# TensorE's filler products left out at the entries of four stages of a two-layer Perceiver kernel

## The chip, the cores and the metric

The kernel runs on one core of a Trainium2 chip. Its time is device microseconds of one launch, taken as the median of several runs. TensorE (PE in the profile) has a clock with two levels here, 2.4 GHz (a granted clock of 1.0) and 1.2 GHz (0.5); the profile records which was granted.

## The reference, cut to what matters

`x` is (2, 128, 256) in float32, the context is (2, 2048, 256). Six layers are added to `x` one after the other, each on a layer norm of `x`:

```python
x = x + _L0_xattn_ref(_layernorm(x), ctx_2048, Wq, Wk, Wv)        # 32 heads of 8, context of 2048
x = x + _L0_attn_ref(_layernorm(x), ...)                          # 16 heads of 128, causal
x = x + _L0_ffn_ref(_layernorm(x), w1, w3, w2)                    # ternary weights, 682 hidden
x = x + _L1_xattn_ref(_layernorm(x), ctx_2048, ...)               # decayed sum of the context, two norms
x = x + _L1_attn_ref(_layernorm(x), ...)                          # phases: sin, cos, running sums, 32 heads
x = x + _L1_ffn_ref(_layernorm(x), gate_w, ...)                   # 16 experts of 176, top 4, one shared of 704
```

The next layer norm needs the sum of the whole layer before it. So at each entry TensorE ends one layer's last products, VectorE adds them to `x` and takes the norm with two short steps on ScalarE, and TensorE then turns the normed tile and goes on.

## The kernel before, in words

One program per engine, its order written out by hand, with semaphores between the engines. The 256 rows are two batches (`b` = 0, 1) of 128 rows, one tile each. The stages follow each other: cross attention over the context (until about 180 us), self attention (about 180 to 257), feed-forward (to 270), the summary of the second layer, which is computed by VectorE, ScalarE and GpSimd alone at this point (to 276), the phase stage (to 336) and the experts (to the end).

`keep_warm(n, bank)` (line 377) issues `n` products of a tile of ones with itself, 128x256 in float16, into a PSUM bank whose content nobody reads (its matmul is line 381). They have no wait of their own and stand in TensorE's order where they are called. The table `WARM` (line 200) gives their number per stage entry, by the number of the stage's layer norm: 0 is the cross attention, 1 the self attention, 2 the feed-forward, 5 the phase stage, 6 the experts. The calls:

- self attention, line 436, inside `tensor_attention`: two value products of batch 0 are issued (`value_half`, line 416), then a wait for `heads_taken`, then 14 filler products, then the wait for `xa_low` (VectorE's line 365) and a third value product. `turn_xa` (line 408) turns batch 1, and the loop over heads begins (line 451).
- feed-forward, line 717: 19 filler products, then the two batches are turned (line 721) and the hidden products follow (line 729).
- phase stage, line 878: 58 filler products, then batch 0 is turned (line 883), and the convolution's products follow (line 894), with batch 1 turned after six of them; then the queries' products (line 901).
- experts, line 386 in `ln_transpose`: 24 filler products, then both batches are turned (line 391), VectorE copies (line 333), the router's products (line 1185) and the experts' products (line 1225) follow. ScalarE loads a function table (line 1269), applies the first gates (line 1275) and prepares weights (line 1251) for GpSimd (line 1257).

Further calls in the cross attention (`WARM[0]` = 20 at the start, and six of 4 or 6 products) stay as they are.

Of the kernel before, what the change touches and what calls it, by code (L numbers as in the profile page):

```python
# [53 lines left out]
def build_program(nc, io):  # L54
    ctx = ExitStack()
    with ctx:
        sems = {}

        def sem(name):
            if name not in sems:  # L60
                sems[name] = ctx.enter_context(nc.semaphore(name))
            return sems[name]
# [134 lines left out]
        LN_OF = {"xattn": 0, "attn": 1, "ffn": 2, "summary": 3, "summary2": 4, "phase": 5, "moe": 6}  # L197
        CHAIN = (("summary", 0), ("summary2", 0), ("summary", 1), ("phase", 0), ("summary2", 1), ("phase", 1))

        WARM = {0: 20, 1: 14, 2: 19, 5: 58, 6: 24}  # L200


        @block.sync
# [173 lines left out]
        def keep_warm(n, bank):  # L377

            o = ones[:].bitcast(F16)
            for _ in range(n):  # L380
                nc.tensor.matmul(ps[:, bank, 0:256], o[:, 0:P], o, start=True, stop=True)  # L381

        def ln_transpose(pe, k, bank):

            if k != LN_OF["xattn"]:
                keep_warm(WARM[k], 0)
            for b in range(B):
# [23 lines left out]
        def tensor_attention(pe):  # L411
# [23 lines left out]
            pe.wait_ge(sem("heads_taken"), 1)  # L435
            keep_warm(WARM[LN_OF["attn"]], 7)
            pe.wait_ge(sem("xa_low"), 1)
# [277 lines left out]
        def tensor_ffn(pe):  # L715
            T = nc.tensor
            keep_warm(WARM[LN_OF["ffn"]], 0)
            for b in range(B):
# [157 lines left out]
        def tensor_phase(pe):  # L876
            T = nc.tensor
            keep_warm(WARM[LN_OF["phase"]], 0)

# [809 lines left out]
        def _(pe):  # L1689
# [73 lines left out]
            pe.wait_ge(sem("ones_set"), 1)  # L1763
            keep_warm(WARM[LN_OF["xattn"]], 0)
            pe.wait_ge(sem("x_loaded"), 32)
# [142 lines left out]
```

## Time and profile before

| | us |
|---|---|
| median of 3 runs | 418.57 (418.25 to 418.73) |
| the profiled execution's own time | 418.47 |
| its span | 416.7 |
| PE busy | 390.9 (94%) |
| DVE (VectorE) busy | 303.2 (73%) |
| ACT (ScalarE) busy | 264.6 (64%) |
| POOL (GpSimd) busy | 208.4 (50%) |
| mean granted clock | 0.992 |

The profiled execution took 1.8 us more than its span; that part lies outside the recorded instructions. Times in the profile count from the span's start. A line of the timeline gives the start, the time over which a group of like instructions ran, engine, line, operation, tiles, count, and in brackets the idle time before it with what ended it. Ends of matmuls are modelled, so that neighbouring groups can overlap by a few tenths of a microsecond.

### The profile page before, as it was taken

How to read it: one execution, taken by the hardware profiler on the slowest of the kernel's cores; microseconds unless marked ns; L12 is line 12 of the kernel's file. 1: busy time of each engine (PE TensorE's matmuls, PEld its weight loads, DVE VectorE, ACT ScalarE, POOL GpSimd, SP SyncE). 2: the span in 40 equal slices, each digit the busy share in tenths (PEclk: the TensorE clock that was granted, in tenths of full speed). 3: DMA queues.
4: the chain of work that ended last, by engine and by line, in shares of the span. 5: the costliest groups of instructions: out<-in, count | busy, mean ns of one | idle time of the engine just before them, and what ended most of it. 6: DMA issues, size and time to landing. Idle time of an engine off the chain costs nothing.

```text
span 416.7 us, 14345 instructions
## 1 busy us (share of the span) xinstructions
PE 390.9 (94%) x6017; PEld 326.3 (78%) x6017; DVE 303.2 (73%) x687; ACT 264.6 (64%) x543; POOL 208.4 (50%) x259
## 2 busy tenths in 40 slices
PE   6979999999999999889999999999889998999997
PEld 4656667777667777669999897878778887989995
DVE  6788989997888887767999976778997658222220
ACT  3457878888888888976544543724999235544441
POOL 2468757765567775105654430610598536445530
PEclk8989999999999999999999999999999999999999
DMA  4097651542321100280000017210000670000000
GB/s 161 6 336 223 206 165 49 180 129 75 96 78 42 31 28 3 105 327 4 2 2 1 2 43 304 63 78 1 1 2 3 238 324 0 2 2 2 0 2 25
DMA packets 10833, 34.78 MB, mean 83 GB/s; under 512 B 2193, under 2 KB 7313, under 8 KB 8977
## 3 DMA queue, kind: packets, MB, share of 16 engines
q1 hardware_dynamic: 10480, 33.08, 23.2%
q8 instruction: 48, 0.79, 0.8%
q10 hardware_dynamic: 288, 0.79, 0.5%
q14 instruction: 17, 0.13, 0.1%
HBM read 33.60 MB, written 0.26 MB: 81 GB/s over the span
## 4 chain that ended last, share of the span: by engine, by line
PE 62%; DVE 22%; POOL 6%; issue 5%; ACT 3%; DMA 1%; SPq 0%; DVEq 0%; POOLq 0%; ACTq 0%
PE ps L1748 10%; PE ps L1225 8%; PE ps L1703 8%; PE ps L1211 6%; PE ps L1735 4%; PE ps L1718 3%; PE ps L953 3%; PE ps L935 2%; PE ps L451 2%; PE ps L894 2%; PE ps L901 2%; PE ps L512 2%; PE ps L1199 1%; DVE sb_big L1454 1%; PE ps L381 1%
## 5 line engine op out<-in xcount | busy, mean ns | idle before, releaser
L1669 ACT ACTIVATE sb_arena<-ps 128x1024 f32<-128x1024 f32 x128 | 123.4, 1019 | 22.2 <-PE ps L1735 21.5
L1748 PE MATMUL ps<-sb_arena 128*25 128x128 f32 (+1 forms) x2048 | 69.0, 274 | 0.3 <-ACT sb_arena L1669 0.3
L1748 PEld LDWEIGHTS ps<-sb_arena 128*25 128x25 f32 (+1 forms) x2048 | 50.4, 97 | 7.6 <-ACT sb_arena L1669 0.7
L1703 PE MATMUL ps<-sb_halves 128*128 128x512 f32 x192 | 54.4, 419 | 1.7 <-DVE sb_arena L1473 1.0
L1257 POOL TENSOR_TENSOR sb_halves<-sb_big,sb_halves 128x704 fp32r<-128x704 f32 x20 | 33.7, 1689 | 38.7 <-ACT sb_halves L1251 38.7
L1323 DVE SCALAR_TENSOR_TENSOR sb_arena<-ps,sb_w_q,sb_arena 128x176 f32<-128x176 f32 x40 | 15.9, 401 | 42.7 <-ACT sb_arena L1275 42.5
L1703 PEld LDWEIGHTS ps<-sb_halves 128*128 128x128 f32 x192 | 34.5, 192 | 14.4 <-issue 6.2
L1225 PE MATMUL ps<-sb_halves 128*128 128x352 f32 x240 | 42.9, 332 | 2.0 <-POOL sb_halves L1257 2.0
L1563 POOL TENSOR_TENSOR sb_big<-sb_arena 128x256 f32<-128x256 f32 x31 | 19.0, 614 | 49.2 <-DVE sb_arena L1434 49.2
L541 POOL TENSOR_TENSOR sb_halves<-sb_big,sb_halves 128x256 fp32r<-128x256 f32 x28 | 21.0, 771 | 43.9 <-ACT sb_halves L525 43.9
L1225 PEld LDWEIGHTS ps<-sb_halves 128*128 128x128 f32 x240 | 39.1, 189 | 3.3 <-DVE sb_arena L1323 1.7
L1151 POOL TENSOR_TENSOR sb_mid<-sb_mid 128x512 f32<-128x512 f32 x16 | 22.0, 1377 | 22.6 <-DVE sb_mid L1051 22.4
L1275 ACT ACTIVATE sb_arena<-ps 128x176 f32<-128x176 f32 x40 | 12.6, 318 | 32.4 <-PE ps L1225 32.4
L1735 PEld LDWEIGHTS ps<-sb_w_ri,sb_arena 32*128 32x128 f16 x1024 | 15.1, 93 | 17.7 <-issue 13.5
L1735 PE MATMUL ps<-sb_w_ri,sb_arena 32*128 32x128 f16 x1024 | 26.1, 218 | 2.4 <-ACT sb_arena L1669 1.3
L451 PE MATMUL ps<-sb_halves 128*128 128x256 f32 x192 | 27.6, 293 | 0.6 <-DVE sb_halves L359 0.6
L1211 PE MATMUL ps<-sb_mid,sb_arena 128*128 128x256 f32 (+1 forms) x112 | 26.9, 382 | 0.0
L1473 DVE COPY sb_arena<-ps 128x1024 f16<-128x1024 f16 x32 | 22.0, 688 | 5.5 <-PE ps L1718 4.6
L451 PEld LDWEIGHTS ps<-sb_halves 128*128 128x128 f32 x192 | 24.6, 190 | 1.5 <-issue 0.8
L1454 DVE TENSOR_TENSOR sb_big<-sb_arena 128x256 f32<-128x256 f32 x32 | 23.1, 723 | 3.6 <-ACT sb_arena L1661 3.3
L602 ACT ACTIVATE sb_arena<-sb_arena 128x128 f32<-128x128 f32 x32 | 12.6, 396 | 20.4 <-DVE sb_arena L670 20.4
L1585 POOL TENSOR_TENSOR sb_uacc<-sb_uacc,sb_gprod 128x256 f32<-128x256 f32 x30 | 23.7, 791 | 2.4
(240 smaller groups left out, 848.3 us busy)
## 6 DMA issues: line engine op xcount, KB each, us to landing
sb_arena<-in_ctx SPq DMA_DIRECT2D x32, 128.0 KB, 2.4
sb_mid<-in_w_down SPq DMA_DIRECT2D x1, 3584.0 KB, 12.6
sb_big<-in_w_gu SPq DMA_DIRECT2D x1, 3520.0 KB, 11.9
sb_mid<-in_w_ffn SPq DMA_DIRECT2D x3, 768.0 KB, 4.4
sb_big<-in_w_gu SPq DMA_DIRECT2D x1, 2112.0 KB, 7.6
sb_big<-in_w_q SPq DMA_DIRECT2D x2, 1024.0 KB, 6.2
sb_big<-in_w_k SPq DMA_DIRECT2D x2, 1024.0 KB, 5.8
sb_big<-in_w_v SPq DMA_DIRECT2D x2, 1024.0 KB, 5.9
```

The lines of the kernel that those rows point to most:

```text
L451: ins = T.matmul(ps[:, i % 2, w * 256:w * 256 + 256], qk_half[:, i % 2, c, w, kt], xa_half[:, d, kt], start=(n + kt == 0), stop=(n == 2 an ...
L1151: G.tensor_tensor(pa[:, j % 3, :, 0], pa[:, j % 3, :, 0], pa[:, j % 3, :, 1], ALU.add).then_inc(sem("out_summed"), 1)
L1211: i = T.matmul(ps[:, b, 0:D], HT[0:w, n % 4, u, b], w_down[0:w, t], start=(n + u == 0), stop=(n == DT // 2 - 1 and u == 1))
L1225: i = T.matmul(ps[:, 2 + k % 4, 0:2 * EI], xe_half[:, c, kt, b * P:b * P + P], gu_half[:, u % 2, d, kt], start=(n + kt == 0), stop=(n == 2 ...
L1257: nc.gpsimd.tensor_tensor(gu_half[:, u % 2, 1], unit_weights(u), gu_half[:, u % 2, 0].bitcast(F32), ALU.subtract).then_inc(sem("gu_low"), 1)
L1454: V.tensor_tensor(knb, kraw[:, t % 2].rearrange("p (h d) -> p h d", d=XD), krs[:, t % 2, :, None].to_broadcast([P, XH, XD]), ALU.mult).the ...
L1473: V.tensor_copy(kT[:, t % 2], ps[:, 7 if t else 5].bitcast(F16).rearrange("p (g m) -> p g m", g=GROUPS)).then_inc(sem("k_ready"), 1)
L1585: G.tensor_tensor(uacc[:, t // MB], uacc[:, t // MB], gprod[:], ALU.add).then_inc(sem("ctx_weighted"), 1)
L1669: nc.scalar.activation(probs[:, n % P_SLOTS].rearrange("p a g n -> p a (g n)"), ps[:, bank:bank + 2], ACT.Exp, scale=XD ** -0.5).then_inc( ...
L1703: i = T.matmul(ps[:, 7], ctx_half[:, t % 2, c, kt], wkv_half[:, d, kt], start=(n + kt == 0), stop=(n == 2 and kt == KT - 1))
L1735: i = T.matmul(ps[:, 2 * (n % 3) + j % 2, gg * P:(gg + 1) * P], kT[rows, t % 2, 4 * half + gg], qT_x[rows, t // MB, 4 * half + gg], start= ...
L1748: i = T.matmul(ps[32 * gg:32 * gg + m, 6, j * P:(j + 1) * P], v_sb[:, t % V_SLOTS, 4 * gg + j, head], probs[:, n % P_SLOTS, a, gg], start= ...
```

## The change

The numbers of filler products at four of the five entries are set to zero. Nothing else is edited: no wait, no order and no other product changes.

```diff
-        WARM = {0: 20, 1: 14, 2: 19, 5: 58, 6: 24}
+        WARM = {0: 20, 1: 0, 2: 0, 5: 0, 6: 0}
```

The helper that the table feeds:

```python
        def keep_warm(n, bank):
            o = ones[:].bitcast(F16)
            for _ in range(n):
                nc.tensor.matmul(ps[:, bank, 0:256], o[:, 0:P], o, start=True, stop=True)
```

## Rows read from the trace of the kernel before

**Rows 1.** The page: busy time by engine, and TensorE's clock by slice.

```profile
PE 390.9 (94%) x6017; PEld 326.3 (78%) x6017; DVE 303.2 (73%) x687; ACT 264.6 (64%) x543; POOL 208.4 (50%) x259
...
PEclk8989999999999999999999999999999999999999
```

**Rows 2.** Windows: stretch, length, busy time by engine, then PEclk, DMA share, GB/s.

```profile
6.00:8.00 2.00, 0.50 (x3) 0.30 (x4) 1.70 (x5) 1.65 (x5) 1.43 (x3) 0.93 0.60 185
6.00:13.00 7.00, 5.50 (x22) 4.34 (x23) 4.59 (x12) 2.96 (x10) 2.31 (x5) 0.76 0.17 53
23.00:30.00 7.00, 5.62 (x134) 4.22 (x134) 6.05 (x15) 3.85 (x6) 4.68 (x8) 0.76 0.99 358
24.00:26.00 2.00, 1.00 (x6) 0.83 (x4) 1.90 (x4) 1.67 (x4) 1.84 (x3) 0.69 0.99 352
```

**Rows 3.** Timeline of PE around the two low stretches.

```profile
7.23 0.41 PE L391 MATMUL ps<-sb_id,sb_xn 128*128 128x128 f32 x2 [2.25 <-DVE sb_xn L313]
7.91 0.69 PE L391 MATMUL ps<-sb_id,sb_xn 128*128 128x128 f32 x2 [0.27 <-DVE sb_xn L313]
...
19.30 1.63 PE L1703 MATMUL ps<-sb_halves 128*128 128x512 f32 x6
...
23.38 0.63 PE L1718 MATMUL ps<-sb_id,sb_big 128*32 128x128 f16 x32 [1.36 <-DVE sb_arena L1441]
25.00 2.90 PE L1703 MATMUL ps<-sb_halves 128*128 128x512 f32 x6 [1.00 <-DVE sb_arena L1473]
```

**Rows 4.** Chain of work that ended last: start, length, filler products at the low and the full clock.

```profile
8.60 1.28 PE ps L381 x6
...
336.30 2.62 PE ps L381 x24
```

**Rows 5.** Timeline of PE at the entry of the self attention.

```profile
181.80 1.70 PE L381 MATMUL ps<-sb_ones 128*128 128x256 f16 x14
183.69 0.51 PE L416 MATMUL ps<-sb_halves 128*128 128x256 f32 x2 [0.18 <-DVE sb_halves L365]
184.30 0.44 PE L408 MATMUL ps<-sb_id,sb_xn 128*128 128x128 f32 x2
185.35 1.66 PE L451 MATMUL ps<-sb_halves 128*128 128x256 f32 x12 [0.61 <-DVE sb_halves L359]
```

**Rows 6.** Timeline of PE at the entry of the feed-forward.

```profile
257.30 2.24 PE L381 MATMUL ps<-sb_ones 128*128 128x256 f16 x19
259.60 0.44 PE L721 MATMUL ps<-sb_id,sb_xn 128*128 128x128 f32 x2
...
260.64 3.96 PE L729 MATMUL ps<-sb_arena,sb_big 128*128 128x128 f16 x48
```

**Rows 7.** Timeline of PE at the entry of the phase stage.

```profile
270.15 6.51 PE L381 MATMUL ps<-sb_ones 128*128 128x256 f16 x58
276.49 0.43 PE L883 MATMUL ps<-sb_id,sb_xn 128*128 128x128 f32 x2
277.64 3.15 PE L894 MATMUL ps<-sb_mid,sb_xnT 128*128 128x288 f32 x12 [0.73 <-DVE sb_xnT L839]
```

**Rows 8.** Timeline of all engines at the entry of the experts.

```profile
337.47 0.38 DVE L313 TENSOR_SCALAR sb_xn<-sb_x,sb_mv,sb_rstd 128x256 f32<-128x256 f32 x1
...
338.06 0.41 DVE L313 TENSOR_SCALAR sb_xn<-sb_x,sb_mv,sb_rstd 128x256 f32<-128x256 f32 x1 [0.21 <-ACT sb_rstd L375]
...
339.39 0.69 DVE L333 COPY sb_xnT<-ps 128x512 f32<-128x512 f32 x1 [0.92 <-PE ps L391]
...
341.06 4.12 PE L1225 MATMUL ps<-sb_halves 128*128 128x352 f32 x24
...
343.53 0.53 ACT L1275 ACTIVATE sb_arena<-ps 128x176 f32<-128x176 f32 x2
343.94 0.78 ACT L1251 CAST sb_halves<-sb_big 128x704 fp32r<-128x704 f32 x1
...
346.63 3.63 PE L1225 MATMUL ps<-sb_halves 128*128 128x352 f32 x21 [1.45 <-POOL sb_halves L1257]
```

## The prediction

> **What bounds the kernel now.** I read the page first, then the chain of work that ended last, then the timeline around each of the four entries, and last the granted clock in the stretches where it was not full. The page shows PE busy for 94% of the span and its clock a little low in two of the first slices only [rows 1]. The chain crosses the four entries in a different way each time, and that is what the reader should see first. At the self attention the filler ends at 183.50 and PE then still waits for VectorE's line 365 [rows 5]. At the feed-forward the filler ends at 259.54 and the first turn starts at 259.60, when the normed tile is there [rows 6]. At the phase stage the first turn starts at 276.49, while VectorE's norms are what the chain runs through [rows 7]. Only at the experts does the chain run through the filler itself: 24 products, 2.62 us, with the turns behind them [rows 4, 8].
>
> So as work, three of the four groups are hidden. What they may do is keep PE's clock up. What a fall costs can be read in the first 30 us. The record has a low stretch within 6 to 13 us and one within 23 to 30, each with a mean clock of 0.76 over 7 us. Time at 0.5 lowers that mean by half its share, so each lasted 2 x 0.24 x 7 = 3.4 us. The stretches 6 to 8 (0.93) and 24 to 26 (0.69) hold 2 x 0.07 x 2 = 0.28 and 2 x 0.31 x 2 = 1.24 us of it: the falls stand at 7.7 and 24.8, the rises at 11.1 and 28.2 [rows 2]. Ahead of the first PE had been idle for 2.25 us [rows 3]; it stopped at 7.23 - 2.25 = 5.0, and the clock fell at 7.7. Ahead of the second there were two idle times, 1.36 and 1.00 us, with 0.63 us of work between [rows 3]; PE stopped at 23.38 - 1.36 = 22.0, and the clock fell at 24.8. Both falls came some 2.7 us after PE had first stopped, with more than 2.2 us of idle time, and both ended 3.2 us after PE had taken up steady work again (7.91 and 25.00).
>
> **What work costs at the low level.** Six products of line 1703 ran 2.90 us against 1.63, a ratio of 1.78 [rows 3]. The filler took 1.28/6 = 213 ns against 2.62/24 = 109 ns, 1.95 [rows 4]. Two turns of line 391 took 0.69, two of line 408 0.44 at the full level [rows 3, 5]. I take 1.85 for dense products: of t us at the low level, t x (1 - 1/1.85) = 0.46 t is lost. A whole low stretch in dense work costs 3.4 x 0.46 = 1.6 us, which is the upper end for a short gap.
>
> **Self attention, 14 products.** Removed: 1.70 us of hidden work, no gain, because line 365 ends the wait either way. In its place PE is idle from about 181.9, where the filler took over, to 183.69 (1.8 us), works 0.51 + 0.44, and waits 0.61 more for the heads [rows 5]: 2.4 us of idle time. That is like the second fall in the trace (2.36 us idle with 0.63 of work between). With the fall 2.7 us after the stop, the low stretch runs from 184.6 to 188.0, and dense head products stand on the chain from 185.35. They lose 2.65 x 0.46 = 1.2 us. Ends: 0 (the clock stays) and 1.6. The 1.45 us of idle ahead of line 1225 at 346.63 let the clock stand [rows 1, 8], and 1.8 is not far above it, so I take a little less, 1.0.
>
> **Feed-forward, 19 products.** Removed: 2.24 us of hidden work. The first turn waits for the normed tile either way, so no gain. Idle time: 257.3 to 259.6, 2.3 us in one piece, as long as the 2.25 that preceded a fall [rows 3, 6]. Low from about 260.0 to 263.4: one pair of turns slower by some 0.2, and of the 48 hidden products of line 729, which last 3.96 us from 260.64, the part until 263.4 runs at the low level; half of the loss of its first 0.8 us hides in the wait for batch 0's low half, which leaves about 2.4 x 0.46 = 1.1. These products have only 128 columns, 82 ns each, and none like them stands in a low stretch; their loss could be less. I take 1.1, ends 0 and 1.6.
>
> **Phase stage, 58 products.** Removed: 6.51 us of hidden work. PE is idle from about 270.2 to 276.49, 6.3 us. The clock falls at about 273, long before PE is back. It rises some 3.2 us after steady work is taken up: line 894 starts 1.1 us after the turn, so the rise is between 279.7 (counted from the turn at 276.49) and 280.9 (counted from 277.64) [rows 7]. Of the dense float32 products, 2.3 us lie before 280.3, 2.6 us with the delay of the turn: 2.6 x 0.46 = 1.2, and 0.3 for the turn itself (0.69 against 0.43) [rows 3, 7]. That is 1.5 us, all of it on the chain, since the phases on VectorE and ScalarE wait for these products. Two rises are few to go by; one that comes 1.5 us earlier or later gives the ends, 0.8 and 2.2.
>
> **Experts, 24 products.** Removed: 2.62 us that are on the chain. What is late next is the second normed tile: line 313 starts at 338.06 and ends at 338.47. The turns of batch 0 can now go ahead, and those of batch 1 start at about 338.52 and end 0.44 later, at 338.96, against 339.37, just ahead of the copy at 339.39 [rows 5, 8]: a gain of 0.4. Against this stands the idle time: from 336.3 to the first normed tile at 337.85, then two turns, a wait for the second tile, two turns, and a wait for the copy of 0.69 [rows 4, 8]. By the same 2.7 us the clock falls at 339.0 and rises at 342.4; line 1225 starts at 341.06 - 0.4 = 340.7, so 1.7 us of it run slow and lose 0.8. This hits a chain with slack: the first unit's 12 of the 24 products (half of 4.12 us) would be done at 340.7 + 2.1 + 0.8 = 343.6, while ScalarE could begin its two gates at 343.53 - 0.4 = 343.1. Half of their 0.53 us behind 343.6 is 343.9, where line 1251 started before (343.94) [rows 8]. So the entry comes out at about -0.1 (the gain nearly given back), with ends of -0.4 (no fall) and +0.8 (slow turns and both slow units).
>
> **The sum.** 1.0 + 1.1 + 1.5 - 0.1 = 3.5 us. On the profiled execution that is a span of 416.7 + 3.5 = 420.2 and a time of 418.47 + 3.5 = 421.97; its own time is 0.10 below the median of the three runs, so the forecast is 418.57 + 3.5, about 422.0. Nothing downstream absorbs it: the entries stand one after the other on the data path of x, and PE is busy 94% of the span.
>
> **Where a page speaks against this.** The trace shows falls after idle pieces of only 2.25 us, or 1.36 and 1.00 [rows 3]. The Trainium skill (TensorE: Matmul & The Clock Gate, section Why this matters for your kernels) asks only that long PE-idle gaps between bursts be avoided; of the four gaps only the phase stage's is long in its sense. By that rule two of my terms would vanish; it is the first rival.
>
> **Rivals.**
> 1. Only the long gap drops the clock. The short ones, 1.8 and 2.3 us and the broken one at the experts, leave it up; 1.45 us did at 346.6 [rows 8]. Then 1.5 - 0.4 = +1.1, 419.7. The falls at 7.7 and 24.8 speak against it [rows 2, 3].
> 2. One of the two short gaps falls, the other not, since the point of the fall relative to the work could differ between executions. With 1.5 and -0.1 and about 1.2 for one of them that is +2.6, 421.2.
> 3. Falls everywhere, and longer than in the trace: turns and the thin router products between the gaps might not count for PE, so that each low stretch covers dense work in full. Then 1.6 + 1.6 + 2.2 + 0.4 = 5.8, 424.4. Against it: the work behind each gap is as dense as at 25 us, where 3.2 us sufficed [rows 2, 3]. The Trainium skill (same page, Part 4: PE-mode transpose) says that turns don't count as PE work in the same way; by that, this rival would be likelier.
> 4. Not slower: the clock is not lost at any entry that matters. The mechanism is a rise in time: at the phase stage the turn at 276.49 would have to bring the full level before line 894 starts at 277.64, and the short gaps would have to pass. What is left is the experts' gain of 0.4: 418.2. It decides if the level is back within 1.1 us of the first work; the trace took about 3.2 us twice [rows 2, 3].
>
> That the filler is not really removed can be excluded: `keep_warm` loops over the number in the table.
>
> **How the numbers follow.** All entries pay about as costed: 0.50, 422.0. Rival 1: 0.14. Rival 2: 0.20. Rival 3: 0.10. Rival 4: 0.06. A measurement of this kernel can tell about 0.2%, 0.84 us, from no change, so within 0.2% means 417.7 to 419.4. Rival 4 lies there, and the lower part of rival 1 (a phase term of 0.8 gives +0.4): 0.06 + 0.04 = 0.10. Faster by over 0.2% would need twice the one gain there is: 0.03. Slower: 0.87. The range leaves out rival 4 and the longer half of rival 3. It reaches from rival 1 with its small phase term (+0.4 is 419.0, of which I take in all but the last 0.2) past the main case with the three ends high (1.6 + 1.6 + 2.2 - 0.1 = 5.3, 423.9) a little into rival 3: 419.2 to 424.2.
>
> **What the profile would show.** Right: no line 381 after 20 us; PEclk below 1 in a stretch after 184, 259, 273 and 339, each about 3.4 us long but for the phase stage's of 7; line 451's first 12 products over 2.5 us where they took 1.66 [rows 5]; the first 12 of line 894 near 5 us where they took 3.15; line 333 at the experts 0.4 after the second line 313 where it came 0.9 after. Wrong: a full clock at 260 to 263 or 185 to 188 (rival 1 or 2), low stretches of 7 us behind short gaps (rival 3), or products of line 894 at their old 3.15 us (rival 4).

## The result and the profile after

| | before | after |
|---|---|---|
| median | 418.65 us, 4 runs | 423.18 us, 4 runs |
| ratio | | 1.0112, 95% interval 1.0091 to 1.0132 |
| span of the profiled execution | 416.7 | 421.7 |
| mean granted clock | 0.992 | 0.972 |
| PE busy | 390.9 | 385.3 |

The change costs 4.5 us. TensorE is busy for 5.6 us less, though the filler that is gone had taken 1.70 + 2.24 + 6.51 + 2.62 = 13.1 us: the work that is left takes some 7.5 us longer, and the mean clock is lower. The forecast was 422.0 in 419.2 to 424.2.

The page of the changed kernel; the clock's line is to be held against [rows 1]:

```profile
PE 385.3 (91%) x5902; PEld 320.0 (76%) x5902; DVE 302.8 (72%) x687; ACT 264.8 (63%) x543; POOL 208.5 (49%) x259
...
PEclk9989999999999999989999999959999998999999
```

The second line says it: a clock below 1 in a slice near 186 us, one near 275 to 285 and one near 347. The windows view of the changed kernel, with PEclk third from the end, sizes them:

```profile
184.00:192.00 8.00, 6.70 (x40) 6.33 (x41) 3.05 (x9) 4.69 (x13) 2.12 (x3) 0.79 0.46 178
257.00:268.00 11.00, 8.60 (x76) 6.66 (x75) 7.59 (x20) 6.28 (x13) 3.74 (x5) 1.00 0.24 101
274.00:286.00 12.00, 6.52 (x17) 4.57 (x18) 6.84 (x19) 2.11 (x11) 1.44 (x2) 0.57 0.09 37
344.00:352.00 8.00, 6.90 (x35) 6.59 (x35) 5.38 (x21) 3.90 (x9) 1.70 (x1) 0.79 0.41 176
```

Worked as for [rows 2]: 2 x 0.21 x 8 = 3.4 us low at the self attention, none at the feed-forward, 2 x 0.43 x 12 = 10.3 at the phase stage, 3.4 at the experts. What that does to the work is in PE's timeline, beside [rows 5 to 8]:

```profile
184.64 0.47 PE L416 MATMUL ps<-sb_halves 128*128 128x256 f32 x2 [1.81 <-DVE sb_halves L365]
...
186.21 2.77 PE L451 MATMUL ps<-sb_halves 128*128 128x256 f32 x12 [0.61 <-DVE sb_halves L359]
...
261.94 0.44 PE L721 MATMUL ps<-sb_id,sb_xn 128*128 128x128 f32 x2 [2.12 <-DVE sb_xn L313]
...
262.98 3.97 PE L729 MATMUL ps<-sb_arena,sb_big 128*128 128x128 f16 x48
...
278.81 0.69 PE L883 MATMUL ps<-sb_id,sb_xn 128*128 128x128 f32 x2 [6.16 <-DVE sb_xn L834]
280.17 5.70 PE L894 MATMUL ps<-sb_mid,sb_xnT 128*128 128x288 f32 x12 [0.68 <-DVE sb_xnT L839]
...
343.00 0.44 PE L391 MATMUL ps<-sb_id,sb_xn 128*128 128x128 f32 x2 [1.61 <-DVE sb_xn L313]
343.62 0.44 PE L391 MATMUL ps<-sb_id,sb_xn 128*128 128x128 f32 x2 [0.18 <-DVE sb_xn L313]
...
345.75 5.65 PE L1225 MATMUL ps<-sb_halves 128*128 128x352 f32 x24
```

The idle times that stand in the filler's places are 1.81, 2.12, 6.16 and 1.61 us. Behind them the same products took 2.77 us for 1.66, 5.70 for 3.15 and 5.65 for 4.12, but 3.97 for 3.96 at the feed-forward, where the clock had stayed up.

The span can be cut at events that both timelines have: the first turn of line 408; the second take of line 656, on VectorE, which ends the entry of the self attention here; the first turn of line 721; the first add of line 801; the first turn of line 883; the second take of line 1013; the first add of line 1074; the copy of line 333; the last add of line 1345. Lengths between them in us, from the two profiled executions:

| from, to | before | after | difference |
|---|---|---|---|
| start, line 408 | 180.09 | 180.96 | +0.87 |
| line 408, line 656 (entry of the self attention) | 9.12 | 10.62 | +1.50 |
| line 656, line 721 | 70.39 | 70.36 | -0.03 |
| line 721, line 801 (feed-forward) | 10.51 | 10.51 | 0.00 |
| line 801, line 883 | 6.38 | 6.36 | -0.02 |
| line 883, line 1013 (entry of the phase stage) | 9.41 | 12.17 | +2.76 |
| line 1013, line 1074 | 49.57 | 49.58 | +0.01 |
| line 1074, line 333 (turns of the experts) | 3.92 | 3.53 | -0.39 |
| line 333, line 1345 (rest of the experts) | 74.30 | 74.66 | +0.36 |

So the difference is made in three places and, the start aside, nowhere else: +1.50, +2.76, and -0.39 given back by +0.36. Their sum, 4.23 us, is what the change did in this execution. The 0.87 ahead of line 408 lies before anything that was changed; below it varies from one execution to the next with every kernel.

### The profile page after: what moved, and what is told of

Its sections match the earlier page's. It is cut to its first block, busy times and chain, and to the rows that moved or that the text cites. A ratio compares the mean times of both kernels' runs of the same rounds, so it can differ in the third digit from the quotient of the medians.

```text
span 421.7 us, 14116 instructions
## 1 busy us (share of the span) xinstructions
PE 385.3 (91%) x5902; PEld 320.0 (76%) x5902; DVE 302.8 (72%) x687; ACT 264.8 (63%) x543; POOL 208.5 (49%) x259
## 4 chain that ended last, share of the span: by engine, by line
PE 65%; DVE 19%; POOL 6%; issue 5%; ACT 2%; DMA 1%; SPq 0%; DVEq 0%; POOLq 0%; ACTq 0%
PE ps L1748 11%; PE ps L1225 9%; PE ps L1703 9%; PE ps L1211 6%; PE ps L1735 4%; PE ps L1718 3%; PE ps L953 3%; PE ps L894 3%; PE ps L935 2%; PE ps L451 2%; PE ps L901 2%; PE ps L512 2%; PE ps L1199 1%; POOL sb_mid L1151 1%; ACT sb_arena L1669 1%
## 5 line engine op out<-in xcount | busy, mean ns | idle before, releaser
L1703 PEld LDWEIGHTS ps<-sb_halves 128*128 128x128 f32 x192 | 34.6, 193 | 14.5 <-issue 6.2
L1225 PE MATMUL ps<-sb_halves 128*128 128x352 f32 x240 | 44.6, 340 | 0.8 <-POOL sb_halves L1257 0.8
L1225 PEld LDWEIGHTS ps<-sb_halves 128*128 128x128 f32 x240 | 40.6, 195 | 2.2 <-issue 1.0
L451 PE MATMUL ps<-sb_halves 128*128 128x256 f32 x192 | 28.7, 301 | 0.6 <-DVE sb_halves L359 0.6
L451 PEld LDWEIGHTS ps<-sb_halves 128*128 128x128 f32 x192 | 25.7, 198 | 1.5 <-issue 0.8
```

The source lines that it names most:

```text
L451: ins = T.matmul(ps[:, i % 2, w * 256:w * 256 + 256], qk_half[:, i % 2, c, w, kt], xa_half[:, d, kt], start=(n + kt == 0), stop=(n == 2 an ...
L1225: i = T.matmul(ps[:, 2 + k % 4, 0:2 * EI], xe_half[:, c, kt, b * P:b * P + P], gu_half[:, u % 2, d, kt], start=(n + kt == 0), stop=(n == 2 ...
L1703: i = T.matmul(ps[:, 7], ctx_half[:, t % 2, c, kt], wkv_half[:, d, kt], start=(n + kt == 0), stop=(n == 2 and kt == KT - 1))
```

## The experiments

**One entry at a time.** Theory A is the prediction's: the filler keeps the clock up, and each entry pays for the work that it then does at the low level. The rivals are a restart cost of PE that has nothing to do with the clock (B), and costs that exist only together (C).

```diff
-        WARM = {0: 20, 1: 14, 2: 19, 5: 58, 6: 24}
+        WARM = {0: 20, 1: 0, 2: 19, 5: 58, 6: 24}      # attention alone
+        WARM = {0: 20, 1: 14, 2: 0, 5: 58, 6: 24}      # feed-forward alone
+        WARM = {0: 20, 1: 14, 2: 19, 5: 0, 6: 24}      # phase stage alone
+        WARM = {0: 20, 1: 14, 2: 19, 5: 58, 6: 0}      # experts alone
```

> Only the self attention's filler (14 products) is left out. Theory A (the clock): the granted clock falls shortly after the turn of batch 1 and stays low for about 3.4 us, the first 12 products of line 451 take 2.8 us instead of 1.66, and the time rises by 1.5 us where it falls so, by less or nothing where it falls elsewhere or not at all; median +1.0 to +1.6. Theory B (what costs is the restart of PE after an idle time, whatever the clock): the products are slow, or start late, with the clock at 1.0. Theory C (each cost comes only together with the others): 0.

> Only the feed-forward's filler (19 products) is left out. In the changed kernel's profiled execution this entry cost nothing and its clock stayed full. Theory A: it varies between executions: 0 where the clock stays, +1.1 to +1.6 where it falls, and mean granted clock and time move together; median +0.3 to +1.1. Theory B: the same small value in every execution.

> Only the phase stage's filler (58 products) is left out. Theory A: the clock is low when PE comes back in every execution, and the first 12 products of line 894 take up to 5.7 us instead of 3.15; the time rises by 1.3 to 2.8 us, by how late the clock rises. Theory B: products at their old length and another idle time. My prediction had 1.5 with ends at 0.8 and 2.2; the changed kernel's profile shows 2.76, so above 2.2 in the median says that the term was undersized, below it that this execution was a late one.

> Only the experts' filler (24 products) is left out. Theory A: the turns start 0.4 us earlier, then the clock falls in line 1225's first 24 products (5.5 us instead of 4.1), and slack ahead of ScalarE's gates takes most of it: -0.4 to +0.3, median about 0. Rival: the slack is not there, and the slow products cost their full 1.4 us: +1.0.

Measured, each against the kernel before on the same chip (median 419.07, 35 runs), with the difference of its own entry in one profiled execution. For the feed-forward that profile is the repetition further down; in its first one the start up to line 408 was 5.8 us longer than before's, and its entry shows +1.46 with 3.4 us low:

| left out | median | ratio, 95% interval | own entry | low there |
|---|---|---|---|---|
| attention | 421.13 | 1.0060 (1.0030 to 1.0091) | +2.48 | 6.8 |
| feed-forward | 420.62 | 1.0018 (0.9988 to 1.0049) | +1.53 | 3.4 |
| phase stage | 421.30 | 1.0041 (1.0017 to 1.0065) | +1.74 | 6.8 |
| experts | 420.72 | 1.0021 (0.9995 to 1.0047) | +1.74 | 6.8 |

In every one of these profiles all other lengths of the table above stand within 0.04 us of before, the start aside. Each entry pays alone, which rules out C as it was put. Whether the costs simply add up is open. The four ratios add up to 1.4%, and the changed kernel measured 1.1 in an interval of 0.9 to 1.3; but the four medians stand 2.06, 1.55, 2.23 and 1.65 us above before's, 7.5 together, and so do the four profiles, against 4.5 for the changed kernel. For the feed-forward and the experts the ratio's interval takes in no change, so their cost rests on the profiles. Two of the attention's twelve executions, 425.73 and 425.95, raise its ratio; three of the 35 of before (423.81, 424.49, 424.52) were as far off.

The expected medians held for the phase stage alone. The attention's +2.06 lies above +1.6, the feed-forward's +1.55 above +1.1, and the experts' +1.65 above +0.3 and above the +1.0 of its rival.

The attention alone, PE's timeline, beside [rows 5]:

```profile
184.25 0.71 PE L416 MATMUL ps<-sb_halves 128*128 128x256 f32 x2 [1.82 <-DVE sb_halves L365]
184.76 0.69 PE L408 MATMUL ps<-sb_id,sb_xn 128*128 128x128 f32 x2
186.06 2.90 PE L451 MATMUL ps<-sb_halves 128*128 128x256 f32 x12 [0.61 <-DVE sb_halves L359]
188.76 1.48 PE L416 MATMUL ps<-sb_halves 128*128 128x256 f32 x6
190.04 2.08 PE L451 MATMUL ps<-sb_halves 128*128 128x256 f32 x12
```

The idle time is the same 1.82 us as in the changed kernel, and yet the clock was low for longer, which its windows view shows (0.34 x 2 x 10 = 6.8 us):

```profile
183.00:193.00 10.00, 8.14 (x44) 7.71 (x45) 4.02 (x12) 5.10 (x15) 2.76 (x4) 0.66 0.45 169
```

Here already the products of line 416 and the turns are slow, and the second head's products too. One gap, two prices, 1.50 and 2.48: a cost by the length of the idle time (B) would have given one.

The phase stage alone, PE's timeline, beside [rows 7], and its windows view, 2 x 0.38 x 9 = 6.8 us low:

```profile
277.20 0.69 PE L883 MATMUL ps<-sb_id,sb_xn 128*128 128x128 f32 x2 [6.17 <-DVE sb_xn L834]
278.57 4.68 PE L894 MATMUL ps<-sb_mid,sb_xnT 128*128 128x288 f32 x12 [0.68 <-DVE sb_xnT L839]
```

```profile
274.00:283.00 9.00, 5.12 (x14) 3.61 (x15) 5.34 (x16) 2.03 (x10) 0.86 (x2) 0.62 0.00 0
```

The same products took 4.68 us for 3.15, where the changed kernel, low for 10.3 us, had taken 5.70.

The experts alone, PE's timeline, beside [rows 8]:

```profile
338.89 0.61 PE L391 MATMUL ps<-sb_id,sb_xn 128*128 128x128 f32 x2 [0.18 <-DVE sb_xn L313]
340.28 1.89 PE L1185 MATMUL ps<-sb_w_rt,sb_xnT 128*128 128x17 f32 x8 [0.78 <-DVE sb_xnT L333]
342.00 5.85 PE L1225 MATMUL ps<-sb_halves 128*128 128x352 f32 x24
```

and its windows view, 2 x 0.38 x 9 = 6.8 us low:

```profile
338.00:347.00 9.00, 7.77 (x32) 7.14 (x33) 4.97 (x19) 3.45 (x9) 0.03 (x1) 0.62 0.50 213
```

The router's eight products took 1.89 us; the changed kernel, whose clock fell only later, ran them in 1.07. Then the first unit's products took 3.72 us for 2.19 on the chain. The slack ahead of ScalarE's gates was used up, and the entry lost 1.96 us behind the turns and gained 0.22 at them. The gain was smaller than the expected 0.4 because the second pair of turns, too, ran at the low level (0.61 for 0.44).

**The executions as a whole.** With theory A executions of one kernel with a lower mean clock should be longer. Low time is 2 x (1 - clock) x span:

```
changed kernel   422.80 us   clock 0.972   low 23.6 us
                 422.81      0.971             24.4
                 423.54      0.972             23.6
                 425.51      0.964             30.5
                 426.13      0.963             31.4
kernel before    418.47      0.992              6.7
```

The last row of the changed kernel is the repetition below. Seven more microseconds at the low level go with 2 to 3 more of time. Among the executions of the kernels with one entry changed the picture is mixed. Without the experts' filler, seven with a clock of 0.983 or 0.984 took 420.47 to 421.48 us, and of the four with 0.987 or 0.988 three took 418.75 to 420.02 and one 421.27; without the phase stage's, the four with 0.979 or 0.980 took 421.42 to 422.20, and seven with 0.983 or 0.984 took 420.19 to 421.41. Without the feed-forward's filler the expectation that clock and time move together failed: seven executions with 0.987 or 0.988 have a median of 420.10 us, five with 0.992 one of 420.80. The record can miss low time at the start (last section), so the mean clock is a weak witness, and the case rests on the stretches of the profiles.

**What can replace the filler?**

```diff
-            keep_warm(WARM[LN_OF["phase"]], 0)
+            for _ in range(60):
+                T.transpose(ps[:, 0, 0:P], id32[:], id32[:])
```

> At the phase stage's entry the 58 filler products are replaced by 60 turns (128x128, float32) into the same bank; they keep PE occupied for about the same 6.6 us. Theory A with turns as good as products: the clock stays full, line 894's first 12 products take 3.15 us, and the entry costs 0. Theory A with turns that don't count: PE is occupied all the time, and yet the clock falls at about 273 and stays low until 3 to 5 us after line 894 has begun; 12 products take 4.5 to 5.7 us and the entry costs 1.7 to 2.8. Theory B (restart after idle time): 0, because PE is never idle.

Measured: 419.24 us beside 418.79 of the kernel before. The turns kept PE occupied, and the clock stayed up. Windows and PE's timeline of this kernel (line 883 of before is its 884, line 894 its 895):

```profile
271.00:278.00 7.00, 6.74 (x62) 6.50 (x60) 6.40 (x19) 2.03 (x10) 1.45 (x2) 1.00 0.32 131
```

```profile
270.81 6.71 PE L879 MATMUL ps<-sb_id 128*128 128x128 f32 x60
277.36 0.38 PE L884 MATMUL ps<-sb_id,sb_xn 128*128 128x128 f32 x2
278.42 3.15 PE L895 MATMUL ps<-sb_mid,sb_xnT 128*128 128x288 f32 x12 [0.68 <-DVE sb_xnT L839]
```

The entry cost 0.12 us, because the 60 turns end a little after the normed tile is there. In this one execution turns of float32 held the full level as well as the products do.

**Half of the filler, early or late.** The phase stage's 58 products were cut to 29, once at their old place, once behind a wait that puts them just ahead of the turn.

```diff
-        WARM = {0: 20, 1: 14, 2: 19, 5: 58, 6: 24}
+        WARM = {0: 20, 1: 14, 2: 19, 5: 29, 6: 24}     # both
...
+            pe.wait_ge(sem("ln_stats"), chained("summary2", 0))     # the late one
             keep_warm(WARM[LN_OF["phase"]], 0)
```

> Phase stage's filler cut to its first 29 products: they end at about 273.4, and PE is idle for 3.1 us before the turn. Theory A: the last stretch before the work matters; the clock falls in most executions, cost 0.5 to 2.8 at this entry. Theory B: a cost by the length of the idle time, about half of what leaving out all 58 costs.

> Phase stage's filler cut to 29 products, issued only after the second batch of norm statistics is there (at about 273.3), so that PE is idle for 3.1 us and then works until the turn at 276.5. Theory A: if the clock falls, it does so in the filler or the idle time and is back or nearly back when line 894 starts: cost 0 to 0.8. Theory B: 0.

Measured: 420.42 us early, 419.05 late, 418.79 for the kernel before. PE's timeline of the early half:

```profile
270.36 3.34 PE L381 MATMUL ps<-sb_ones 128*128 128x256 f16 x29
276.68 0.44 PE L883 MATMUL ps<-sb_id,sb_xn 128*128 128x128 f32 x2 [2.99 <-DVE sb_xn L834]
277.84 4.84 PE L894 MATMUL ps<-sb_mid,sb_xnT 128*128 128x288 f32 x12 [0.72 <-DVE sb_xnT L839]
```

and of the late half:

```profile
273.88 3.34 PE L381 MATMUL ps<-sb_ones 128*128 128x256 f16 x29 [3.05 <-DVE sb_mv L814]
277.06 0.38 PE L884 MATMUL ps<-sb_id,sb_xn 128*128 128x128 f32 x2
278.17 3.15 PE L895 MATMUL ps<-sb_mid,sb_xnT 128*128 128x288 f32 x12 [0.73 <-DVE sb_xnT L839]
```

Both left PE idle for 3 us. Early, the entry cost 1.68 us; late, nothing (0.04 at the turn, given back behind it). That speaks against B once more, since the early kernel starts its turn at full speed (0.44) and is slow only afterwards: the clock fell at 278.1, just after line 894 began. It is one execution of each, so it isn't shown that the late half always suffices.

**The experts' filler cut to what fits.** 24 products ran past the normed tile. 14 end before it.

```diff
-        WARM = {0: 20, 1: 14, 2: 19, 5: 58, 6: 24}
+        WARM = {0: 20, 1: 14, 2: 19, 5: 58, 6: 14}
```

> Experts' filler cut from 24 to 14 products, so that it ends at about 337.8, before the first normed tile is there (337.85); all others stay. Theory A: the clock stays full, the turns no longer wait for the filler, and the entry gains the whole 0.4 us, which stays to the end (segment from the last add of the phase stage to the end shorter by 0.4). Rival: the gain is lost again in waits behind it, or the clock falls: 0 or a loss of up to 1.7.

Measured: 419.70 beside 418.79, and nevertheless a gain where it was looked for: the turns came 0.39 us earlier and the rest of the experts was 0.04 shorter, with the clock at 1.0 from 30 us on. The single time is higher because the start of this execution, up to line 408, was 1.64 us longer than before's, in code that is the same.

**A version that might beat both.**

```diff
-        WARM = {0: 20, 1: 14, 2: 19, 5: 58, 6: 24}
+        WARM = {0: 28, 1: 14, 2: 19, 5: 58, 6: 14}
```

> A version that might beat both: experts' filler at 14 products, and at the kernel's start 28 products where there were 20, since the kernel before sat idle for 2.25 us ahead of its first turns and then had a low clock in 8 to 11 us. Theory A: -0.4 at the experts in the profile; at the start the low stretch disappears in some executions, up to -0.4 more when the context loop is reached; median -0.4 to -0.8, hardly above what differs between executions. Rival: the start is bound by other engines and the DMA queue, and only the 0.4 stays.

Measured: 417.89 us median against 419.32; the ratio is 0.9981, 95% interval 0.9953 to 1.0008, so a gain is possible and not certain. Six of the eight executions took 417.48 to 418.16, all below the 418.32 of before's fastest of 13; the other two took 421.85 and 424.04, above all of them. Its span in the profile is 415.7. The windows of this kernel at its start, beside the clock of 0.93 in 6 to 8 us and 0.76 in 6 to 13 in [rows 2]:

```profile
8.00:11.00 3.00, 2.81 (x16) 2.23 (x17) 2.11 (x6) 0.93 (x4) 1.00 (x2) 1.00 0.00 0
11.00:14.00 3.00, 3.00 (x16) 2.24 (x15) 2.51 (x8) 1.96 (x10) 1.23 (x2) 1.00 0.00 0
```

The first low stretch is gone, the start up to line 408 is 0.65 us shorter, the experts' turns come 0.39 earlier. How much of the 0.65 is the filler's and how much the usual scatter of the start is open; no profile with 20 products at the start was shorter there than before's.

**Two repetitions**, to see how far an entry's price differs between executions.

> The kernel without the feed-forward's filler once more, for another execution's profile. Theory A: the entry costs 0 if the clock stays at 1.0 there and 1.1 to 1.6 if it falls; both were seen. A cost between, or a cost with a full clock, would speak against it.

> The changed kernel once more, for another execution's profile. Theory A: the sum of the entries goes by how long the clock is low in each: attention 1.5 (3.4 us low) or 2.5 (6.8 us low), feed-forward 0 or 1.5, phase stage 1.7 or 2.8, experts 0 or 1.7; between the entries nothing changes by more than 0.05.

Without the feed-forward's filler: 420.54 us. Its entry cost 1.53, PE's timeline beside [rows 6]:

```profile
260.09 0.44 PE L721 MATMUL ps<-sb_id,sb_xn 128*128 128x128 f32 x2 [2.13 <-DVE sb_xn L313]
260.71 0.69 PE L721 MATMUL ps<-sb_id,sb_xn 128*128 128x128 f32 x2 [0.18 <-DVE sb_xn L313]
261.19 5.13 PE L729 MATMUL ps<-sb_arena,sb_big 128*128 128x128 f16 x48
```

The first pair of turns ran at the full level, the second at the low one, and the 48 products took 5.13 us for 3.96. The changed kernel had the same gap (2.12 us) and no fall.

The changed kernel again: 426.13 us. Attention +2.50 (6.8 us low), feed-forward +1.54 (3.4), phase stage +2.39 (10.3), experts -0.39 and +0.68 (3.4): 6.7 in all, besides +0.96 at the start. Everything between the entries stood within 0.03. All four entries paid. The attention's and the feed-forward's amounts are the expected ones; the phase stage's and the experts' lie between the two values that were named for each, so these prices are not two fixed steps.

## Why the prediction held, and where its steps were off

**The mechanism** held: three of the four groups were hidden work, and taking them away lost nothing but the clock. This rests on the entries taken one by one, on the slow products in the low stretches, and on the turns and the late half, which kept the clock up and cost 0.12 us and nothing. No cost appeared with a full clock (feed-forward in the changed kernel, the late half, the turns), and none outside the entries.

**The size of the sum** was low: 3.5 forecast, 4.5 in the medians, 4.2 and 6.7 in two profiles. That the median fell into the range was in part luck: the first profile's attention and phase terms cost 1.8 us more than forecast, and its feed-forward 1.1 us less, while the repetition, where every entry paid, and one execution of the first four (425.51) lie above the range. By its terms:

| term | forecast (ends) | measured in profiles |
|---|---|---|
| attention | 1.0 (0 to 1.6) | 1.50, 2.48, 2.50 |
| feed-forward | 1.1 (0 to 1.6) | 0.00, 1.53, 1.54 |
| phase stage | 1.5 (0.8 to 2.2) | 1.74, 2.39, 2.76 |
| experts | -0.1 (-0.4 to 0.8) | -0.03, +0.29, +1.74 |

- *The times of the falls.* "2.7 us after PE had first stopped", taken from the start for three of the terms, did not carry over. The windows view of the changed kernel, whose clock was at 1.00 ahead of each of these:

```profile
186.00:187.00 1.00, 0.80 (x4) 0.83 (x5) 0.48 (x2) 0.70 (x5) 0.00 (x0) 0.67 0.99 418
275.00:276.00 1.00, 0.00 (x0) 0.00 (x0) 0.93 (x3) 0.30 (x2) 0.72 (x1) 0.55 0.09 34
346.00:347.00 1.00, 1.00 (x7) 1.00 (x7) 0.86 (x7) 0.50 (x3) 0.00 (x0) 0.89 1.06 459
```

  So the clock fell at 186.3, 275.1 and 346.8. PE had stopped at 184.64 - 1.81 = 182.8, at 278.81 - 6.16 = 272.7 and at 343.00 - 1.61 = 341.4: the falls came 3.5, 2.4 and 5.4 us later. Over all profiles with an entry's filler gone the delay was 1.7 to 5.4 us, and with it moved how much dense work the low stretch hit. At the experts the fall came 1.0 us after line 1225 had begun and not ahead of it, so that a cost near the forecast there is in part luck too.
- *Attention.* The step that failed is the discount from 1.2 to 1.0 on the word of the 1.45 us at line 1225, and the upper end. That end took one low stretch of 3.4 us as the longest a short gap can bring; two of three executions had 6.8. PE was back at 184.25 and dense from 186.06, and the second head's products still ran slow at 190.
- *Feed-forward.* Both outcomes were in the range, but none of the executions lay near the value taken; it is 0 or 1.5. The loss of the 128-column products, said to be possibly less, was 1.17 of 3.96 us, close to the 1.1 taken.
- *Phase stage.* The step that failed is "rises some 3.2 us after steady work is taken up". Line 894 started at 280.17 in the changed kernel, 5.70 us of its products were slow through to the turn of batch 1 at 285.71, and the clock was low for 10.3 us where my reckoning had 7. In the three profiles without this filler the level rose 3.1, 4.4 and 5.2 us after line 894 had begun; the 3.2 us of the two rises in the first 30 us is the short end of that. (The 2.6 us of slow work in the sum is 280.3 - 277.64, without the turn's delay; with it 2.3 remain, 0.1 us less of cost.)
- *Experts.* The gain at the turns was 0.39 against 0.4, and with a short low stretch the slack took up most of the loss (-0.03 in all), though the stretch lay elsewhere than worked out. With the long one of 6.8 us, which began in the second pair of turns, it did not, and the router's products, for which I had charged nothing, grew by 0.82. The upper end of 0.8 was exceeded.

**The signs named beforehand**: the lows at the attention, the phase stage and the experts came (at 186.3, 275.1 and 346.8 where 184, 273 and 339 were named, with everything shifted by 0.9 us at the first and 5.1 at the last), the one at 259 didn't in this execution; line 451's first 12 products took 2.77 (over 2.5 was named), line 894's 5.70 (near 5), the copy of line 333 came 0.53 after the second tile (0.4). **Rival 1** falls: the attention paid in all three profiles without its filler, the feed-forward in two of three. **Rival 2** describes the changed kernel's first profile, with the phase term larger. **Rival 3**, longer low stretches, describes its repetition: 426.1 against the 424.4 worked out; but its reason, that turns don't count, is spoken against by the 60 turns that held the clock. The Trainium skill (TensorE: Matmul & The Clock Gate, Part 4: PE-mode transpose) says that a turn doesn't count as PE work in the same way; the measurement decides otherwise for these float32 turns, 60 of which kept a clock of 1.00 for 6.7 us in one execution. **Rival 4** falls: line 894 never started at the full level without filler ahead of it.

Why a gap of the same length costs 0 in one execution and 1.5 in another, or 1.5 and 2.5, is not settled. The code and the idle time are the same to 0.02 us; what differs is when the clock fell and for how long, as at the attention, where it fell 3.5 us after PE's stop for 3.4 us in one profile and 1.9 us after it for 6.8 us in the two others. What sets that moment no run here shows.

## What to carry to other kernels

TensorE's idle time at a stage's entry is not free, even where another engine is what everybody waits for: price it by the dense work that follows it, at roughly 0.45 us for each microsecond that this work spends at the low level (5.70 us for 3.15 at line 894), and give it a range rather than a value, since one gap paid 0 or 1.5 us and another 1.5 or 2.5. Filler was worth its place here where it ended just before the data arrived; where it runs past them, as the experts' 24 products did, cutting it to fit kept the clock and gained 0.4 us at the entry in both profiles that tried it. To find what a small change did where the start of a kernel scatters by more than the effect, cut the timelines at common events and compare the pieces.

## What the runs showed that was not expected

- Between events that neither an edit nor a low stretch touches, lengths repeat within 0.05 us over all profiles, while the start up to line 408, with 20 filler products in it, scattered from 180.09 to 181.73 us, and was 185.92 in one more.
- PEclk can stand at 1.00 at the start of a profile while work runs slow. The kernel without the attention's filler, windows and PE's timeline:

```profile
8.00:13.00 5.00, 5.00 (x16) 3.94 (x17) 2.80 (x6) 1.26 (x6) 0.90 (x2) 1.00 0.00 0
```

```profile
1.05 4.45 PE L381 MATMUL ps<-sb_ones 128*128 128x256 f16 x20 [1.05 <-DVE sb_ones L1379]
...
11.09 2.92 PE L1703 MATMUL ps<-sb_halves 128*128 128x512 f32 x6
```

  That is 0.22 us for a filler product and 0.49 for one of line 1703, the pace of the low level [rows 3, 4]. By this the level seems to be recorded only from the first time it changes, so that mean clocks of different executions can differ by some microseconds of unrecorded low time.
- Eight float32 products of 17 columns (the router's) took 1.89 us at the low level against 1.07, a factor of 1.77, near the 1.78 of line 1703's 512 columns [rows 3].
